# A two-layer graph network: quotients by tile, overlapped stages between the layers, and added waits in the gathers

**Profiler page.** The page is one execution under the profiler, slowest core; times in us unless marked ns, Lnnn a source line. Parts: engine busy times, 40 slices in busy tenths (PEclk is TensorE's granted clock), DMA queues, the critical chain, the costliest instruction groups (busy, mean ns, idle before and its releaser), DMA issues.

```text
span 3354.7 us, 61657 instructions
## 1 busy us (share of the span) xinstructions
PE 2415.4 (72%) x14541; PEld 2155.2 (64%) x14542; DVE 2006.3 (60%) x3873; ACT 1419.0 (42%) x3494; POOL 1642.3 (49%) x1739
## 2 busy tenths in 40 slices
PE   2777666666676667666856777778778787778787
PEld 1665555555555556555746777777767777777676
DVE  5666666566665656666735555565555565565566
ACT  2544444444444444445523333333333343333335
POOL 5555445454544544545245444454444455445453
PEclk8888888888888888988766777777676677766768
DMA  5333223322332233322022121121111122122121
GB/s 158 92 90 92 83 87 90 88 89 81 91 89 86 84 88 90 90 81 82 23 56 40 37 39 36 38 40 38 37 37 37 37 40 40 38 39 40 36 39 49
DMA packets 318697, 213.52 MB, mean 64 GB/s; under 512 B 169938, under 2 KB 279074, under 8 KB 318642
## 3 DMA queue, kind: packets, MB, share of 16 engines
q0 software_dynamic: 53184, 112.31, 13.3%
q1 hardware_dynamic: 264608, 100.15, 11.6%
q10 hardware_dynamic: 850, 0.43, 0.0%
HBM read 200.69 MB, written 10.29 MB: 63 GB/s over the span
## 4 chain that ended last, share of the span: by engine, by line
another core or an unknown queue 34%; PE 25%; ACT 13%; issue 13%; DVE 9%; ACTq 4%; SPq 1%; DMA 1%; POOL 0%; DVEq 0%; POOLq 0%
PE sums L1380 13%; ACT acc L777 4%; DVE sums L1112 3%; DVE seg_max L1117 2%; ACTq L759 2%; ACT carried L769 2%; PE sums L1399 2%; PE sums L1395 2%; ACT banks L811 2%; PE banks L1480 2%; PE banks L1489 2%; PE banks L1471 1%; ACT sums L797 1%; ACT scale L799 1%
## 5 line engine op out<-in xcount | busy, mean ns | idle before, releaser
L683 POOL DMA_INDIRECT msg<-wx_dram,meta_g x831 | 791.6, 953 | 855.3 <-DVE prod L1278 446.6
L655 POOL DMA_INDIRECT ring_h<-h_dram,meta_g x831 | 784.4, 944 | 778.6 <-ACT banks L811 439.6
L1380 PE MATMUL sums<-onehot,prod 128*128 128x128 f32 x3296 | 850.1, 350 | 422.2 <-ACT acc L777 409.7
L1380 PEld LDWEIGHTS sums<-onehot,prod 128*128 128x128 f32 x3296 | 682.3, 256 | 462.0 <-issue 460.2
L1380 PE MATMUL sums<-onehot,wgt 128*128 128x128 f32 x3296 | 819.9, 339 | 11.8 <-issue 11.7
L1380 PEld LDWEIGHTS sums<-onehot,wgt 128*128 128x128 f32 x3296 | 683.0, 256 | 9.3 <-issue 8.9
L769 ACT ACTIVATE carried<-acc,scale 128x2 f32 x414 | 122.8, 297 | 1054.2 <-remote 681.4
L1395 PE MATMUL sums<-msg,ident 128*128 128x512 f32 x416 | 265.5, 725 | 224.0 <-ACT sums L797 132.1
L777 ACT ACTIVATE acc<-sums 128x1022 f32 x410 | 419.4, 1023 | 0.1
L1147 DVE TENSOR_TENSOR prod<-sums,msg 128x512 f32<-128x512 f32 x208 | 142.8, 687 | 312.3 <-ACT sums L797 170.5
L1399 PEld LDWEIGHTS sums<-neg_ident,seg_max 128*128 128x128 f32 x1664 | 248.4, 214 | 124.8 <-issue 118.0
(11 more groups left out here) (215 smaller groups left out, 3034.9 us busy)
## 6 DMA issues: line engine op xcount, KB each, us to landing
msg<-in_edge_attr SPq DMA_DIRECT2D x207, 256.0 KB
flags<-flag_dram SPq DMA_DIRECT2D x52, 512.2 KB
window<-wx_dram SPq DMA_DIRECT2D x832, 2.0 KB
ring_h<-h_dram,meta_g POOLq DMA_INDIRECT x831
msg<-wx_dram,meta_g POOLq DMA_INDIRECT x831
wx_dram<-msg SPq DMA_DIRECT2D x13, 272.0 KB, 2.1
nodes<-in_x SPq DMA_DIRECT2D x6, 512.0 KB, 6.8
h_dram<-acc SPq DMA_DIRECT2D x12, 256.0 KB
```

Of the source, the lines that this page charges most:

```text
L655: pool.indirect_dma_start(hg[0:n, s % HRING, b, :], None, h_dram, bass.IndirectOffsetOnAxis(ap=meta_g[0:n, s, b:b + 1], axis=0)).then_inc( ...
L683: pool.indirect_dma_start(msg[0:n, s, b, :], None, wx_dram, bass.IndirectOffsetOnAxis(ap=meta_g[0:n, s, b:b + 1], axis=0)).then_inc(L1["ga ...
L1380: ins = pe.matmul(where[:, j, bass.ds(off, P)], what[:, slot, b, :], onehot[:, s, b, :], start=(b == 0), stop=(b == GB - 1), skip_group_ch ...
```

**Timings so far.**

| what | before |
|---|---|
| time, median of 3 runs | 3343.27 us (3342.54 to 3348.39) |
| profiled execution, its own time | 3356.44 us |
| its span | 3354.7 us |
| granted TensorE clock, mean | 0.775 |
| busy: PE, PEld, DVE, ACT, POOL | 72%, 64%, 60%, 42%, 49% |

**Task.**

```python
# layer 0: softmax over the edges of a node, feature by feature
h = maximum(layernorm(x), 0)
msg = h[src] + edge_attr;  s = msg * beta
e = exp(s - segment_max(s, dst)[dst])
agg = segment_sum(msg * e / segment_sum(e, dst)[dst], dst)
x = x + (agg @ H(phm_rule, W) + bias + h)
# layer 1: graph attention, 4 heads of 32
h = maximum(layernorm(x), 0)
Wx = (h @ W.T).reshape(n, 4, 32)
e = leaky_relu((Wx[src] . a[:32]) + (Wx[dst] . a[32:]), 0.2)
ex = exp(e - segment_max(e, dst)[dst])
out = segment_sum(ex / segment_sum(ex, dst)[dst] * Wx[src], dst)
x = x + elu(out)
```

**Modification.** The quotient of a batch is written tile by tile (`quot`) into free slots of the message ring, so that TensorE reads its stationary tiles contiguously. The older factor (`nears`) is copied to PSUM by TensorE instead of ScalarE for the first six batches, and read from SBUF for the others. The means and spreads of the first six batches are found inside the first loop; GpSimd (nine batches) and VectorE (four) subtract the means, and the ReLU moves to the copy after the turn. TensorE takes up turns and weight matmuls of the first batches from the ninth batch of the first loop on, and multiplies the first batch before the last sums of layer 0. VectorE takes over one of four scaled copies of each batch from the seventh to the twelfth. In the gathers of layer 0, the third tile of a group also waits until the maxima of the group four places earlier are subtracted; in layer 1 the fourth tile waits until the logits of the group two places earlier are turned. Cut to its core:

```diff
--- before.py
+++ after.py
@@ -347,26 +349,71 @@
...
         def nears(b):
-            return (diff[:, b % 2, :], hn_row[:, b % 2, :])[b // 2 % 2]
+            if b % NEARS < 4:
+                return (diff[:, b % 2, :], hn_row[:, b % 2, :])[b // 2 % 2]
+            return ring_h[:, b % 4, :]
...
+        def by_tile(flat, b):
+            if b == NBAT - 1:
+                return flat[:, 0:LAST].rearrange("d (t p) -> d t p", t=1)
+            return flat.rearrange("d (p t) -> d t p", t=GB)
+
+        def quot(b):
+            t, w = (1, LAST) if b == NBAT - 1 else (GB, P)
+            return msg[:, QUOT + b % QUOT, 0:t, 0:w]
...
-        HT_ACT = (0, 3, 6, 9, 12)
-        HT_DVE = tuple(b for b in range(NBAT) if b not in HT_ACT)
+        HT_DVE = (7, 9, 11)
+        HT_ACT = tuple(b for b in range(NBAT) if b not in HT_DVE)
+        ABOVE_DVE = (6, 8, 10, 12)
+        ABOVE_POOL = tuple(b for b in range(NBAT) if b not in ABOVE_DVE)
+
+        def turn_bank(b):
+            if b < EARLY:
+                return (sums[:, 0, 0, :], bank[3])[b % 2]
+            return bank[b % 2]
...
+        def wx_by_dve(b, t):
+            return b >= EARLY and t == IN_BANK
+
+        WX_DVE = tuple(b for b in range(EARLY, NBAT - 1))
...
+        def less_mean(eng, b, done):
+            t = len(tiles_of(b))
+            lo = b * GB
+            eng.tensor_tensor(logs(b)[:, 0:t * D].rearrange("p (t d) -> p t d", d=D), nodes[:, lo:lo + t, :],
+                              norm[:, 1, lo:lo + t].rearrange("p (t a) -> p t a", a=1).to_broadcast([P, t, D]), ALU.add
+                              ).then_inc(done, 1)
@@ -650,6 +699,9 @@
...
                 apart(pool)
                 for b in range(GB):
+                    if b == 2 and later(g, 4):
+                        pool.wait_ge(L0["unturned"], g - 3)
+                        apart(pool)
                     n = real_rows(g, b)
                     if n:
                         pool.indirect_dma_start(hg[0:n, s % HRING, b, :], None, h_dram,
...
-                    pool.wait_ge(mid_lifted, b - 3)
+                if b >= NEARS:
+                    pool.wait_ge(mid_lifted, b - NEARS + 1)
+                elif b >= 4:
+                    pool.wait_ge(L0["lifted"], NG - HRING + b % 4 + 1)
...
+
+            for b in ABOVE_POOL:
+                pool.wait_ge(mid_mean, 1 if b < EARLY else 2)
+                less_mean(pool, b, mid_h_pool)
@@ -678,6 +736,9 @@
...
                 for b in range(GB):
+                    if b == 3 and later(g, 2):
+                        pool.wait_ge(L1["msgT"], g - 1)
+                        apart(pool)
...
-            def lift_near0(b):
-                w = LAST if b == NBAT - 1 else GE
-                act.wait_ge(mid_near, b + 1)
-                if b < 2:
-                    act.wait_ge(L0["scanned"], 2 * (NG - 1 + b))
-                else:
-                    act.wait_ge(mid_agg, b - 1)
-                act.activation(near_bank(b)[:, 0:w], nears(b)[:, 0:w], ACT.Copy).then_inc(mid_lifted, 1)
...
-                act.activation(hT[:, b % 2, 0:w], bank[b % 2][:, 0:w], ACT.Copy).then_inc(mid_hT_act, 1)
+                act.activation(hT[:, b % 2, 0:w], turn_bank(b)[:, 0:w], ACT.Relu).then_inc(mid_hT_act, 1)
...
-                if b == 0:
-                    act.wait_ge(normed, 3)
+                act.wait_ge(normed, 3 if b < EARLY else 4)
...
+                for t in tiles_of(b):
+                    if not wx_by_dve(b, t):
+                        n = b * GB + t
+                        ins = act.activation(msg[:, b % WXB, t, :], wx_psum(b, t), ACT.Copy, scale=norm[:, 0, n:n + 1])
...
             def quotient0(b):
-                w = LAST if b == NBAT - 1 else GE
                 dve.wait_ge(mid_quot, b + 1)
-                dve.wait_ge(mid_lifted, b + 1)
-                rows = logs(b)[:, 0:w]
-                dve.scalar_tensor_tensor(rows, near_bank(b)[:, 0:w], 2.0, rows, ALU.subtract, ALU.mult).then_inc(mid_agg, 1)
+                if b < LIFTS:
+                    dve.wait_ge(mid_lifted, b + 1)
+                near = by_tile(near_bank(b) if b < LIFTS else nears(b), b)
+                dve.scalar_tensor_tensor(quot(b), near, 2.0, by_tile(logs(b), b), ALU.subtract, ALU.mult).then_inc(mid_agg, 1)
...
-            for b in range(NBAT):
-                if b + 1 < NBAT:
-                    quotient0(b + 1)
-                finish0(b)
-            dve.wait_ge(measured, 2 * NBAT)
...
-            def above1(b):
-                if b >= 2:
-                    dve.wait_ge(mid_hT_psum, b - 1)
-                for t in range(1 if b == NBAT - 1 else GB):
-                    n = b * GB + t
-                    ins = dve.tensor_scalar(hn[:, b % 2, t, :], nodes[:, n, :], norm[:, 1, n:n + 1], 0.0, ALU.add, ALU.max)
-                ins.then_inc(mid_h, 1)
...
+            def means(lo, hi):
+                link(dve.tensor_tensor(mean_2[:, lo:hi], one[:, lo:hi, 1], two[:, lo:hi, 1], ALU.add))
+                dve.tensor_scalar(norm[:, 1, lo:hi], mean_2[:, lo:hi], -0.5, None, ALU.mult).then_inc(mid_mean, 1)
+
+            def spreads(lo, hi):
+                y, t, v = norm[:, 0, lo:hi], newton[:, lo:hi], spread_v[:, lo:hi]
...
+            for b in range(NBAT):
+                if b + 1 < NBAT:
+                    quotient0(b + 1)
+                finish0(b)
+                if b == EARLY - 1:
+                    dve.wait_ge(measured, NBAT + EARLY)
+                    means(0, EARLY * GB)
+                if b == EARLY:
+                    spreads(0, EARLY * GB)
+            dve.wait_ge(measured, 2 * NBAT)
+            means(EARLY * GB, NT)
+            dve.wait_ge(mid_mean, 2)
...
             def turned1(b):
-                if b not in HT_DVE:
-                    return
                 dve.wait_ge(mid_hT_psum, b + 1)
+                dve.wait_ge(mid_wx_psum, b - 1)
+                dve.tensor_scalar(hT[:, b % 2, :], turn_bank(b), 0.0, None, ALU.max).then_inc(mid_hT_dve, 1)
...
+            def last_wx1(b):
...
+                dve.tensor_scalar(msg[:, b % WXB, IN_BANK, :], wx_psum(b, IN_BANK), norm[:, 0, n:n + 1], None, ALU.mult
+                                  ).then_inc(mid_wx_dve, 1)
+
+            less_mean(dve, 6, mid_h_dve)
+            less_mean(dve, 8, mid_h_dve)
+            spreads(EARLY * GB, NT)
+            turned1(7)
+            last_wx1(6)
+            less_mean(dve, 10, mid_h_dve)
+            last_wx1(7)
+            turned1(9)
+            less_mean(dve, 12, mid_h_dve)
+            last_wx1(8)
+            last_wx1(9)
+            turned1(11)
+            last_wx1(10)
+            last_wx1(11)
+            dve.wait_ge(mid_wx_psum, NBAT)
@@ -1405,26 +1462,16 @@
...
-            sweep_edges(pe, [(4, sums0), (0, turn0), (2, unturn0)], until=NG - 1)
...
-            last(sums0, 3, where=spare_sums0, free=1)
-            last(unturn0, 0)
-            last(sums0, 2, free=1)
-            last(sums0, 1, where=spare_sums0, free=1)
-            last(sums0, 0, free=1)
...
+            def lift_near0(b):
+                pe.wait_ge(mid_near, b + 1)
+                if b < 2:
+                    pe.wait_ge(L0["scanned"], 2 * (NG - 1 + b))
+                else:
+                    pe.wait_ge(mid_agg, b - 1)
+                pe.matmul(near_bank(b), ident[:, :], nears(b), start=True, stop=True).then_inc(mid_lifted, 1)
...
                 for i in range(t):
-                    part = logs(b)[:, 0:LAST] if last else logs(b)[:, i:GE:GB]
-                    ins = pe.matmul(where[:, i * D:(i + 1) * D], part, phm_neg[:, :], start=False, stop=(i == t - 1),
+                    ins = pe.matmul(where[:, i * D:(i + 1) * D], quot(b)[:, i, :], phm_neg[:, :], start=False, stop=(i == t - 1),
...
-            straight(NBAT, [(0, layer_out)])
...
-                for t in range(1 if b == NBAT - 1 else GB):
-                    ins = pe.transpose(bank[b % 2][:, t * P:(t + 1) * P], hn[:, b % 2, t, :], ident[:, :])
+                for t in tiles_of(b):
+                    ins = pe.transpose(turn_bank(b)[:, t * P:(t + 1) * P], logs(b)[:, t * P:(t + 1) * P], ident[:, :])
                 ins.then_inc(mid_hT_psum, 1)
...
-            straight(NBAT, [(0, turn_h), (1, layer_in)])
+            sweep_edges(pe, [(4, sums0), (0, turn0), (2, unturn0)], until=NG - 1)
...
+            last(sums0, 3, where=spare_sums0, free=1)
+            last(unturn0, 0)
+            lift_near0(1)
+            last(sums0, 2, free=1)
+            lift_near0(2)
+            last(sums0, 1, where=spare_sums0, free=1)
+            pe.wait_ge(phm_turned, 1)
+            pe.wait_ge(bias_split, 1)
+            pe.wait_ge(L0["weighed"], NG)
+            pe.wait_ge(L0["multiplied"], NG)
+            layer_out(0)
+            last(sums0, 0, free=1)
+            AHEAD_OUT = 8
+            for b in range(1, NBAT):
+                if b + 2 < LIFTS:
+                    lift_near0(b + 2)
+                layer_out(b)
+                if b >= AHEAD_OUT:
+                    if b == AHEAD_OUT:
```

(151 more changed lines are left out.)

1 line of the change is left out of this document (removed).

**Forecast.** It saw the change acting on the serial stretch between the layers, wholly on the path to the end, and on the gathers' pace. Terms of -13 us and 8 us gained led to 3322 us, range 3280 to 3350.

**After the run.** The edit saved 9.4% of the run time.

| what | before | after |
|---|---|---|
| time, median of 10 runs each, on one chip | 3350.66 us | 3033.23 us (3030.71 to 3045.12) |
| ratio, with its 95% interval | | 0.9058 [0.9037, 0.9078] |
| span of the profiled execution | 3354.7 us | 3026.7 us |
| granted TensorE clock, mean | 0.775 | 0.816 |

The kernel became 9.4% faster, 317 us of the two medians. The page of after: the busy times of its engines, and the shares of the chain that ended last.

A forecast was written before the change was run, and what follows sets the result against it.

The forecast's parts named there:

- I count 8 us: Gathers of both layers: a steadier pace returns part of VectorE's 146.6 us wait for the logits' inputs, likeliest 8 us.
- The gathers usually have slack: Groups of both layers: gathers wait 426.6 us for free slots, so they run as far ahead as the ring allows.
- The prediction's way to be slower: Both layers: shorter lead lets gathers land late, costing 58 us, about 3388 us; chance of slower 0.17.
- Sum: -13 us: Serial stretch between the layers: -3 - 5 - 9 + 4 = -13 us.
- The first addition was to come 3 us sooner: Between the layers: first addition to node rows, put ahead of layer 0's last sums, comes about 3 us sooner.
- The work behind the loop was to lose 9 us: After the loop between the layers: six of thirteen turned batches move ahead into the loop, so 9 us fall away.
- The loop was to lose 5 us of waiting for TensorE and gain 4 of means and spreads: Loop between the layers: VectorE's wait for strided matmuls vanishes, 5 us; first means and spreads inside it add 4.

**Why the prediction had the direction but not the size.**

The prediction was 3322 us, in a range of 3280 to 3350, against 3343.27 before. The change measured 3033.23 us, far below the range. The term for the stages between the layers was too large as well: -13 us, of which about 2.5 came.

**The main cause.** TensorE's signals are held back while GpSimd issues runs of indirect gathers, and the two new waits let these runs go later, at another point of the step and closer to the use of their rows. Before plus these two waits, and nothing else of the change, took 3011.9 us against 3311.82 on the same chip, ratio 0.9096 [0.9075, 0.9118]; the whole change has 0.9058 [0.9037, 0.9078]. In layer 0 the added wait is for TensorE's subtraction of the maxima. The run of gathers now starts when that signal arrives, as the timeline of after shows in one step (TensorE, ScalarE, GpSimd):

```profile
806.29 1.05 PE L1456 MATMUL sums<-neg_ident,seg_max 128*128 128x128 f32 x8
...
807.92 0.69 ACT L854 ACTIVATE wgt<-sums,steep 128x512 f32<-128x512 f32 x1
808.09 0.94 POOL L707 DMA_INDIRECT ring_h<-h_dram,meta_g  x1 [3.57 <-PE sums L1456]
```

The subtraction is done at about 807.3, the exponential starts at 807.92, and the gathers at 808.09 can't delay it any more. From 200 to 1400 us the exponential's waits for late signals fell from 226.1 to 24.4 us, while those of the merge stayed (228.9 and 227.4 us). The layer became 128 us shorter. In layer 1, from 1800 to 3000 us, all waits of VectorE and ScalarE for late signals fell from 694 to 453 us, and the layer became 175 us shorter. The start, up to the first product, became 19 us shorter; with the two waits alone it was 67.0 us long, with the rest of the change and without them 84.2.

**"I count 8 us" for the steadier pace of the gathers: the term that failed.** The two added waits, priced at 8 us, measured 300 us (3311.82 less 3011.9). The prediction named the right mechanism as a possibility, that long runs of gathers hold something up, but as a hold of other transfers, and it priced it at one of the longest stalls, 7.9 us. The stall wasn't an odd one that comes once: before had 57 steps of more than 10 us from product to product, after has none, and the median step of layer 0 fell from 7.29 to 6.30 us. The sign lay on the page of before: 34% of the chain that ended last was put down to "another core or an unknown queue" in a kernel on one core, 1141 us. The prediction never asked what that was. The timeline would have answered: a ScalarE exponential waits 15.57 us as "remote", 12.25 us beyond the end of the matmuls that it reads.

**"The gathers usually have slack": right, and it misled.** GpSimd's long waits for free slots did show lead to spare: in before a group's last gather ended 23.8 us ahead of its first reader in layer 0 and 34.3 us in layer 1 (medians). But an engine with slack still cost time, not by its results coming late but by when it worked. With all indirect gathers replaced by plain loads of fixed rows from another queue the kernel took 2161.52 us, and no TensorE signal was over 0.02 us late.

**The prediction's way to be slower, gathers that land late under a shorter lead: it occurred and didn't decide.** In layer 1, with the gathers let go by VectorE's maxima, VectorE waited 280.1 us in 1200 for rows to land, and layer 1 was shorter yet, 1358.3 us against 1425.8 in after and 1600.8 before. The Trainium skill, "Perfetto Trace Analysis", section "DMA Instruction — SWDGE (GPSIMD)", says that the profile's end of such a GpSimd DMA is when its last descriptor is written, not when the data has moved. The trace agrees: at one place in after a group's last gather ended at 816.95 us, and the copy that waited for its rows started at 819.36.

**Half the lead less was no gain in layer 0.** The same two places, but waiting for VectorE's signals, gave 3110.21 us, ratio 0.9383 [0.9362, 0.9404]. Layer 0 took 1545.0 us, as long as before, though its lead fell from 23.8 to 11.1 us: the exponential no longer waited (1.0 us), but the merge of the sums did, for 439.4 us in place of 228.9. This speaks for the point in the step, that is, for which signals the run covers. It isn't proof: the change itself leaves a lead of 2.8 us there, and in layer 1 the shortest lead (1.8 us, 5.1 in after) went with the shortest time.

**"Sum: -13 us" for the stages between the layers: about 2.5 came.** Product to product the stretch fell from 101.3 to 95.1 us. But up to the end of the last scaled copy, where the rewritten part ends, it fell only from 64.5 to 62.0; the rest lies behind it, in the first gathers and groups of layer 1, and with the two waits alone the whole stretch was as short, 94.7 us. The rewritten stages without the waits took 60.9 us up to that copy, and the kernel 3306.49 us, ratio 0.9985 [0.9953, 1.0017]. Step by step:
- The first addition was to come 3 us sooner, and came 3.3 us sooner.
- The work behind the loop was to lose 9 us for the six batches that move ahead, and from the means to the last scaled copy 9.0 us fell away.
- The loop was to lose 5 us of waiting for TensorE and gain 4 of means and spreads; it grew by 9.8 us. From the third to the eighth batch the wait was gone, but at the loop's start and end it stayed: behind the first addition 4.0 us in all, where it had been 5.1. The quotient, now written tile by tile from operands read with a stride, takes 1.06 us instead of 0.67, about 12 x 0.4 = 5 us. The first spreads took 6.8 us (1494.20 to 1501.04), since four of their operations needed 0.95 to 0.98 us each where others of the same size take 0.18. They ran while GpSimd subtracted means, and each took nearly as long as one of its operations (2.04 / 2 = 1.02 us). In the second spreads GpSimd stopped earlier, and the same operation of line 1248 took 0.20 us:

```profile
1494.59 2.04 POOL L414 TENSOR_TENSOR elu_e<-nodes,norm 128x512 f32<-128x512 f32 x2
...
1495.70 0.98 DVE L1248 TENSOR_TENSOR spread_v<-stats 128x24 f32<-128x24 f32 x1
...
1498.69 0.18 DVE L1251 TENSOR_SCALAR newton<-spread_v 128x24 int32<-128x24 int32 x1
...
1517.19 3.99 POOL L414 TENSOR_TENSOR onehot<-nodes,norm 128x512 f32<-128x512 f32 x3 [18.57 <-DVE norm L1242]
...
1521.27 0.20 DVE L1248 TENSOR_TENSOR spread_v<-stats 128x25 f32<-128x25 f32 x1
```

The Trainium skill, "SBUF — State Buffer", section "Who interferes with whom", says that a VectorE operation with two SBUF inputs contends with a GpSimd operation that reads SBUF, over a shared pair of ports that is an exclusive lock. The trace agrees for three of the four, which have two such inputs: 0.95 to 0.98 us beside GpSimd, and operations of that kind took 0.18 us as soon as GpSimd stopped at 1498.6. The fourth took 0.96 us with one input; the same section has one-input operations in a two-port mode contend as well, and no row here shows the mode. That the stride alone made the quotient slower is argued from its operands; no run isolates it.

**What stays open.** The plain loads differ from the gathers in the issuing engine, in their number and in the choice of rows, so it isn't shown which of these holds TensorE's signals, nor why some signals that end during a run pass at once. Nor is it shown how much of the gain the point in the step brings and how much the shorter lead. TensorE's granted clock rose with the gain, from 0.775 to 0.816 as a mean, and its busy time fell by 130 us; how much of the gain came back by this way was not separated.

**What to carry to other kernels.**

If the chain of waits of a kernel on one core names an unknown or remote source for a large share, take one such wait and compare its end with the end of the instruction that should have released it: here that gap was 12 us in the wait shown, and the two waits that shortened such delays gave the whole gain. An engine with slack can still set the pace by when it works, so the signal that lets GpSimd's runs of indirect gathers go is worth trying like any other parameter, layer by layer: one choice made the first layer 128 us shorter and the second 175, another made the first no shorter and the second 243. Rewriting a serial stretch is bounded by its length: 101 us of 3355 here.

**What the runs showed of the hardware.**

- TensorE's semaphore signals arrived late while GpSimd issued indirect gathers: by up to 12.25 us during 32 gathers in a row and 19.4 us beside 16, and in runs of four mostly until 6 us after the run's start, 1.2 us after its last gather ended. VectorE's were late only during the 32 gathers, by up to 2.2 us, and ScalarE's not at all (0.01 us), as far as they are recorded.
- Without indirect gathers, TensorE's were not late either (0.02 us at most), the kernel took 2161.52 us instead of 3311.82, and the granted clock's mean was 0.955 instead of 0.783 to 0.792 in the runs of before on that chip.
- Small VectorE operations on SBUF took 0.95 to 0.98 us instead of 0.18 to 0.20 while GpSimd's subtractions ran.
